# Preparing an encoder tail inside the last steps of the attention stage before it

**Trace summary.** How to read it: one execution, slowest core, us unless ns; L and a number is a source line. 1 busy time by engine, 2 the same in 40 slices (tenths; PEclk the granted TensorE clock), 3 DMA queues, 4 the chain that set the end, 5 groups by cost and what they waited for, 6 DMA issues and landing times. The chain is left out here.

```text
span 1329.1 us, 23544 instructions
## 1 busy us (share of the span) xinstructions
PE 1178.0 (89%) x7244; PEld 600.5 (45%) x7244; DVE 948.8 (71%) x2170; ACT 757.5 (57%) x1129; POOL 631.5 (48%) x464
## 2 busy tenths in 40 slices
PE   5599999999999999999999929999569999999995
PEld 2133333333333333333233206777437767677674
DVE  2588888888888888888888715555267877877852
ACT  2266666667566766666665515555246756656651
POOL 4165656665566656566655425554101333233242
PEclk9999999999999999999999968999779999999998
DMA  4916526553654375347524022221322232223110
GB/s 107 151 42 114 95 95 102 95 101 93 113 87 99 82 134 87 92 89 132 87 80 59 24 76 72 82 85 64 95 80 96 76 107 87 79 95 99 60 48 25
DMA packets 88187, 115.83 MB, mean 87 GB/s; under 512 B 9664, under 2 KB 61248, under 8 KB 88128
## 3 DMA queue, kind: packets, MB, share of 16 engines
q1 hardware_dynamic: 88128, 115.12, 38.5%
HBM read 81.54 MB, written 33.55 MB: 87 GB/s over the span
## 5 line engine op out<-in xcount | busy, mean ns | idle before, releaser
L296 POOL TENSOR_TENSOR masked_f<-probs_f,maskT_f 128x1024 f32<-128x1024 f32 x128 | 272.5, 2129 | 277.1 <-DVE masked_f L516 110.0
L485 DVE TENSOR_REDUCE row_max_f<-nat_ps_f 128x1 f32<-128x512 f32 x512 | 327.1, 683 | 81.6 <-PE nat_ps_f L676 79.1
L390 ACT ACTIVATE probs_f<-st_ps_f 128x1024 f32<-128x1024 f32 x256 | 251.2, 1023 | 85.9 <-PE st_ps_f L689 84.6
L676 PE MATMUL nat_ps_f<-k_stack_f,q_stack_f 96*128 96x512 bf16 x512 | 169.5, 395 | 39.9 <-DVE row_max_f L485 18.0
L516 DVE TENSOR_TENSOR masked_f<-probs_f,maskT_f 128x1024 f32<-128x1024 f32 x128 | 171.9, 1343 | 5.7 <-issue 3.4
L706 PE MATMUL out_ps_f<-masked_f,v_stat_f 128*32 128x512 f32 x1024 | 141.9, 604 | 3.0 <-POOL masked_f L296 3.0
L706 PE MATMUL out_ps_f<-probs_f,v_stat_f 128*32 128x512 f32 x1024 | 137.2, 608 | 0.5
L676 PEld LDWEIGHTS nat_ps_f<-k_stack_f,q_stack_f 96*128 96x128 bf16 x512 | 40.2, 98 | 215.4 <-DVE row_max_f L485 144.3
L689 PE MATMUL st_ps_f<-q_stack_f,k_stack_f 99*128 99x512 bf16 x512 | 135.3, 383 | 0.4
L1438 ACT ACTIVATE g_E<-g_tm,g_neg_top 128x512 f32<-128x512 f32 x128 | 90.6, 710 | 25.1 <-issue 12.1
L1599 DVE SCALAR_TENSOR_TENSOR g_tm<-g_a_ps,g_col,g_a 128x512 f32<-128x512 f32 x128 | 86.8, 741 | 25.3 <-ACT g_col L1425 16.9
(11 more groups left out here) (140 smaller groups left out, 1903.3 us busy)
## 6 DMA issues: line engine op xcount, KB each, us to landing
adj_in_f<-in_adj SPq DMA_DIRECT2D x16, 1024.0 KB, 5.1
g_neg<-neg SPq DMA_DIRECT2D x32, 512.0 KB, 3.4
part<-qk_part_f SPq DMA_DIRECT2D x16, 768.0 KB, 3.3
q_stack_f<-part SPq DMA_DIRECT2D x96, 128.0 KB, 6.3
k_stack_f<-part SPq DMA_DIRECT2D x96, 128.0 KB, 6.9
neg<-neg_out_f SPq DMA_DIRECT2D x16, 512.0 KB, 11.0
x_in_f<-in_x SPq DMA_DIRECT2D x16, 256.0 KB, 2.8
attn<-attn_sb_f SPq DMA_DIRECT2D x16, 256.0 KB, 2.1
```

Of the source, the lines that this page charges most:

```text
L296: nc.gpsimd.tensor_tensor(masked[:, u % 2, 2:4, :], probs[:, u % 2, 2:4, :], maskT[p][:, 0, u % CH, :].rearrange("p (a n) -> p a n", a=1). ...
L390: nc.scalar.activation(probs[:, u % 2, 2 * pair:2 * pair + 2, :], st_ps[:, 2 * pair:2 * pair + 2, :], ACT.Exp, scale=SCALE).then_inc(exp_d ...
L485: nc.vector.tensor_reduce(row_max[:, g, k // 2, c:c + 1], nat_ps[:, j, :], AX_X, ALU.max).then_inc(nat_used, 1)
L676: nc.tensor.matmul(nat_ps[:, j, :], q_stack[p][0:KROWS, h, c * P:(c + 1) * P], k_stack[p][0:KROWS, h, :], start=True, stop=True).then_inc( ...
```

**Old kernel.**

| | before |
|---|---|
| median of 3 runs | 1329.77 us (1329.73 to 1330.39) |
| profiled execution, own time | 1330.88 us |
| its span | 1329.1 us |
| PE busy | 1178.0 us (89%) |
| DVE / ACT / POOL busy | 948.8 / 757.5 / 631.5 us |
| granted TensorE clock, mean | 0.972 |
| DMA `attn<-attn_sb_f`, issue to landing, median | 2.1 us |
| DMA `x_in_f<-in_x`, issue to landing, median | 2.8 us |

**Reference program.**

```python
scores = jnp.einsum('bhid,bhjd->bhij', q, k) / np.sqrt(dh)
attn = jax.nn.softmax(scores, axis=-1)
for r in range(Wv.shape[0]):
    v_r = (src @ Wv[r] + bv[r]).reshape(Bb, Nn, h, dh).transpose(0, 2, 1, 3)
    mask = (adj_matrix == r)[:, None]
    out = out + jnp.einsum('bhij,bhjd->bhid', attn * mask, v_r)
attn_out = out.transpose(0, 2, 1, 3).reshape(Bb, Nn, Dm) @ Wo + bo
x = _ln(src + attn_out, g1, beta1)
ff = jax.nn.gelu(x @ W1 + b1, approximate=False) @ W2 + b2
return _ln(x + ff, g2, beta2)
# the second layer, a graph attention encoder, reads this
```

**Change tried.** The tail's weights and bias columns are loaded in the last but one step of `attention` into tiles that outlive it. In the last step the inputs and attention outputs of batches 0 and 1 are loaded into the then free adjacency tile. After the loop VectorE adds them and makes both layer norms (roots on GpSimd), TensorE transposes the first and ScalarE scales it. The count for the flag is made in the same phase. The tail starts with these done; SyncE raises its semaphores to match, and its first load is that of batch 2.

```diff
 def attention(...):
+        late = adj_in[:].rearrange("p c n -> p (c n)").bitcast(F32).rearrange("p (k c d) -> p k c d", k=4, d=D)
+        x_bo, res = (qk[:, i].rearrange("p (c d) -> p c d", d=D) for i in range(2))
+        z_first = qk_rest[:, 0].rearrange("p (c d) -> p c d", d=D)
+        norm0 = LayerNorm(ctx, sems, nc, f"a{tag}", consts["neg_half"])
...
+            def load_ahead():
+                bo, W1, b1, W2, b2, g1, beta1, g2, beta2 = ahead["weights"]
+                sp.dma_start(ahead["bo_rows"][:], bo.partition_broadcast(P)).then_inc(ahead_in, 16)
+                with nc.allow_non_contiguous_dma(reason="columns of biases"):
+                    for k, vec in enumerate((g1, beta1, g2, beta2, b2)):
+                        sp.dma_start(ahead["cols"][:, k:k + 1], vec.rearrange("(p a) -> p a", a=1)).then_inc(ahead_in, 16)
+                    sp.dma_start(ahead["b1_col"][:], b1.rearrange("(f p) -> p f", p=P)).then_inc(ahead_in, 16)
+                feed_forward_loads(sp, ahead["w1"], ahead["w2"], W1, W2, ahead_in)
+
+            def load_late():
+                after(adj_cast, B * CASTS)
+                if not general:
+                    after(dist_ready, B)
+                after(attn_stored, 16 * 3)
+                for n in range(2):
+                    sp.dma_start(late[:, 2 * n], x[n].rearrange("(c p) d -> p c d", p=P)).then_inc(late_in, 16)
+                    sp.dma_start(late[:, 2 * n + 1], attn_dram[n]).then_inc(late_in, 16)
+
             def step(b, p, first=False, last=False, b2=True, b3=True):
                 if not first:
                     store_attn(b - 1)
+                if last:
+                    load_late()
+                elif not b2:
+                    load_ahead()
...
             store_attn(B - 1)
+            after(ahead_in, 16 * 9)
...
             batches(pool, step)
+            nc.gpsimd.memset(consts["neg_half"][:], -0.5).then_inc(half_ready, 1)
+            pool.wait_ge(ahead_in, 16 * 9)
+            nc.gpsimd.tensor_tensor(ahead["beta1_b2"][:], ahead["cols"][:, 1:2], ahead["cols"][:, 4:5], ALU.add).then_inc(bias_ready, 1)
+            pool.wait_ge(half_ready, 1)
+            for n in range(2):
+                norm0.take_root(pool, n)
...
             take_attn(B - 1)
+            act.wait_ge(z_turned, 1)
+            act.wait_ge(bias_ready, 1)
+            for dst, bias in ((ahead["yT"], ahead["cols"][:, 1:2]), (ahead["yT_b2"], ahead["beta1_b2"][:, 0:1])):
+                nc.scalar.activation(dst[:], st_ps[:, 0, :], ACT.Identity, scale=ahead["cols"][:, 0:1], bias=bias).then_inc(yT_ready, 1)
...
+            def add_inputs(n):
+                dve.wait_ge(late_in, 16 * 4)
+                dve.wait_ge(ahead_in, 16 * 9)
+                dve.wait_ge(parts_ready, B)
+                if n:
+                    dve.wait_ge(z_ready, n)
+                nc.vector.tensor_tensor(x_bo, late[:, 2 * n], ahead["bo_rows"][:].rearrange("p (a d) -> p a d", a=1).broadcast_to([P, CH, D]),
+                                        ALU.add).then_inc(x_bo_ready, 1)
+                dve.wait_ge(x_bo_ready, n + 1)
+                nc.vector.tensor_tensor(res, x_bo, late[:, 2 * n + 1], ALU.add).then_inc(res_ready, 1)
+                dve.wait_ge(res_ready, n + 1)
+                norm0.take_stats(dve, n, res, z_ready)
+
             batches(dve, step)
+            if not general:
+                dve.wait_ge(dist_used, B)
+                nc.vector.memset(ones[:], 1.0).then_inc(ones_ready, 1)
+                nc.vector.tensor_scalar(other[:], consts["dist_max"][:], 0.25 * CH * N, None, ALU.is_gt).then_inc(other_ready, 1)
+            add_inputs(0)
             normalise(B - 1, 1)
+            norm0.normalise(dve, 0, res, z_first, z_ready)
+            add_inputs(1)
+            if not general:
+                dve.wait_ge(counted, 1)
+                nc.vector.tensor_copy(flag[:], nat_ps[0:1, 0, 0:1]).then_inc(flag_ready, 1)
+            norm0.normalise(dve, 1, res, ahead["z1_ahead"], z_ready)
+            if not general:
+                dve.wait_ge(flag_ready, 1)
...
             for r in range(R):
                 gather(B - 1, q, UNITS - 1, r)
+            if not general:
+                pe.wait_ge(ones_ready, 1)
+                pe.wait_ge(other_ready, 1)
+                nc.tensor.matmul(nat_ps[0:1, 0, 0:1], other[:], ones[:], start=True, stop=True).then_inc(counted, 1)
             pe.wait_ge(norm_ready, B * HG - 1)
             turn_out(B - 1, 1)
             turn_back(B - 1)
             project_out(B - 1)
+            pe.wait_ge(z_ready, 1)
+            for c in range(CH):
+                last = nc.tensor.transpose(st_ps[:, 0, c * P:(c + 1) * P], z_first[:, c, :], ident_f[:])
+            last.then_inc(z_turned, 1)
...
 def encoder_tail(...):
-            load(0, 0)
-            sp.dma_start(bo_rows[:], bo.partition_broadcast(P)).then_inc(bo_in, 16)
+            for semaphore in (x_bo_ready, res_ready, z1_ready, norm1.stats_done, norm1.aggr_done, norm1.var_done, norm1.inv_done):
+                sp.sem_inc(semaphore, 2)
+            for semaphore in (z1_turned, yT_ready, yT_b2_ready):
+                sp.sem_inc(semaphore, 1)
             for p in range(2):
+                sp.sem_inc(loaded[p], 32)
                 sp.sem_inc(h_stored[p], 16)
-            with nc.allow_non_contiguous_dma(reason="columns of biases"):
...
-            feed_forward_loads(sp, w1_sb, w2_sb, W1, W2, w_in)
-            load(1, 1)
-            after(res_ready, 1)
             load(2, 0)
...
-            add_inputs(0, 0, 0)
-            pool.wait_ge(w_in, 16 * 8)
-            nc.gpsimd.tensor_tensor(beta1_b2[:], cols[:, 1:2], cols[:, 4:5], ALU.add).then_inc(bias_ready, 1)
-            pool.wait_ge(half_ready, 1)
-            norm1.take_root(pool, 0)
-            add_inputs(1, 1, 0)
-            norm1.take_root(pool, 1)
...
-            take_y(0, 0)
...
-                turn(z1, z1_ps, z1_turned)
+                turn(z1_first if isinstance(n, int) and n == 1 else z1, z1_ps, z1_turned)
...
-            turn_z1(0)
-            pe.wait_ge(w_in, 16 * 8)
...
-            for n in range(2):
-                measure_first(n)
-                apply_first(n)
...
 def program(...):
-        check_adj(nc, consts, flag)
```

More of the change, by code:

```diff
@@ L51, in phase, with attention @@
     nc.all_engine_barrier()
-def attention(nc, B, x, adj, weights, attn_dram, neg_dram, part_dram, consts, general):
+def attention(nc, B, x, adj, weights, attn_dram, neg_dram, part_dram, consts, ahead, flag, general):
     tag = "g" if general else "f"
@@ L114, in attention @@
         attn_sb = sb("attn_sb", [P, CH, D], F32)
+        late = adj_in[:].rearrange("p c n -> p (c n)").bitcast(F32).rearrange("p (k c d) -> p k c d", k=4, d=D)
+        x_bo, res = (qk[:, i].rearrange("p (c d) -> p c d", d=D) for i in range(2))
+        z_first = qk_rest[:, 0].rearrange("p (c d) -> p c d", d=D)
+        norm0 = LayerNorm(ctx, sems, nc, f"a{tag}", consts["neg_half"])
+        ones, other = sb("ones", [P, 1], F32), sb("other", [P, 1], F32)
         def bank(name):
@@ L124, in attention @@
         miscb = misc[:].bitcast(BF16)
+        ahead_in, late_in, bias_ready = sem("ahead_in"), sem("late_in"), sem("bias_ready")
+        half_ready, ones_ready, other_ready, counted, flag_ready = (
+            sem("half_ready"), sem("ones_ready"), sem("other_ready"), sem("counted"), sem("flag_ready"))
+        x_bo_ready, res_ready, z_ready, z_turned, yT_ready = (
+            sem("x_bo_ready"), sem("res_ready"), sem("z_ready"), sem("z_turned"), sem("yT_ready"))
         w_in, wv_in, waits_passed = sem("w_in"), sem("wv_in"), sem("waits_passed")
@@ L935, in normalise, with encoder_tail @@
         last.then_inc(applied, 1)
-def encoder_tail(nc, B, x, attn_dram, weights, h_dram, consts):
-    bo, W1, b1, W2, b2, g1, beta1, g2, beta2 = weights
-    F = W1.shape[1]
+def encoder_tail(nc, B, x, attn_dram, F, h_dram, consts, ahead):
     FC = F // P
-    ident_f = consts["ident_f"]
+    ident_f, neg_half = consts["ident_f"], consts["neg_half"]
+    w1_sb, w2_sb, bo_rows, cols, b1_col, beta1_b2 = (ahead[k] for k in ("w1", "w2", "bo_rows", "cols", "b1_col", "beta1_b2"))
+    yT, z1_first = ahead["yT"], ahead["z1_ahead"]
     with phase(nc) as (ctx, sems):
@@ L954, in sem @@
             return sems.new(name)
[L956 to L960, removed]
         x_in = [sb(f"t_x{p}", [P, CH, D]) for p in range(2)]
@@ L965, in encoder_tail @@
         z1, z2 = sb("t_z1", [P, CH, D]), sb("t_z2", [P, CH, D])
-        yT = sb("t_yT", [P, N])
-        yT_b2 = [sb(f"t_yT_b2{p}", [P, N]) for p in range(2)]
+        yT_b2 = [ahead["yT_b2"], sb("t_yT_b21", [P, N])]
         gT = [sb(f"t_gT{p}", [P, FC, N]) for p in range(2)]
         hT = [sb(f"t_hT{p}", [P, N]) for p in range(2)]
-        neg_half = sb("t_neg_half", [P, CH])
         norm1, norm2 = LayerNorm(ctx, sems, nc, "t1", neg_half), LayerNorm(ctx, sems, nc, "t2", neg_half)
@@ L976, in encoder_tail @@
```

(37 more changed lines are left out.)

**Predicted.** No engine's work bounds the seam, 23 us of barriers, loads and one serial chain; batch 2's transposes, 16.4 to 18 us earlier, decide. So 17.2 us off 1329.8 gives 1312.6 us, range 1309.8 to 1315.6.

**Outcome.** Change in run time: -1.0%.

| | before | after |
|---|---|---|
| median | 1329.75 us | 1316.96 us |
| ratio, 95% interval | | 0.9898 [0.9869, 0.9928], that is 13.6 us less (9.6 to 17.4) |
| profiled execution, own time / span | 1330.88 / 1329.1 us | 1316.58 / 1314.7 us |
| granted TensorE clock, mean | 0.972 | 0.977 |

Faster, as forecast, but 4.4 us above the forecast of 1312.6 and 1.4 us above the range's upper end. One of the four executions fell in a slower state (1413.99 us at a granted clock of 0.839); the ratio, and the 13.6 us with it, leave it out. The other three took 1311.98, 1316.58 and 1317.34 us, and the interval of the saving, 9.6 to 17.4 us, still holds the 17.2 us of the forecast.

What follows compares the result with a forecast made beforehand.

Steps and rivals of the forecast that it cites:

- the serial chain taken off the start of the tail: Between attention's last copy and the first feed-forward matmul: 23 us of barriers, loads and serial small operations; earlier start reaches the end whole.
- where the tail begins for TensorE: After the branch: tail begins near 781.8 us, first feed-forward matmul near 782.6, 16.6 us earlier.
- its baseline: Tail's start in the kernel before: batch 2's transposes at 810.98 us, from which 16.4 to 18 us were taken off.
- batch 2, as the forecast had it: Tail's start: batch 2's load, landed 785.5 to 787, first sum 1.3 us and chain 6.3 us decide; transposes at 793 to 794.6.
- The attention phase's end: End of attention: VectorE free at 773.1, then norms and batch 1's chain, to near 779.4 us, a loss of 1 us.
- The clock: First feed-forward in the tail: faster clock, 3.7 us where it took 6.1; counted as nothing, since TensorE would wait for batch 2.
- The feared lower clock in the later tail: Tail's 150 us: TensorE, no longer resting 21 us, granted a lower clock; 12% more time there gives about 1331 us; slower 0.02.

**Why the time fell by 13.6 us and not by 17.2.**

**The main cause of the gain is the serial chain taken off the start of the tail.** Before, the tail's first feed-forward matmul came 23.5 us after attention's last copy, behind loads, two sums, statistics, root, norm, transposes and scaling; after, 10.1 us. With the weights' loads and the count moved alone, the kernel took 4.1 us less (2.5 to 5.7) of the whole change's 13.6; at the seam, by the start of batch 2's transposes counted from attention's last mask multiplication, that part is worth 2.5 us of 14.4. So some 9.5 us by the times, and 11.9 us by the marks, come from the first two batches' inputs and norms being made beside attention's last projection, which itself ended only 0.3 us later. The forecast had this mechanism right.

**The forecast's step that failed was where the tail begins for TensorE.** It put the cost of the branch for that engine at nothing: it took the tail's first instruction on GpSimd, 0.5 us behind the branch, for the start of every engine and put the first feed-forward matmul near 782.6 us. It came at 786.62. A branch jumps over the general attention, by a count of the built program about 2,400 instructions on TensorE, 1,300 on VectorE and 350 on ScalarE, and TensorE's branch record lasts 3.71 us; GpSimd and SyncE, with 91 and 182 instructions to jump over, go on within 1 us. With the jumped-over body cut to one instruction per engine, the short jump, the record lasts 0.22 us, the first matmul comes 0.94 us after the branch's start in place of 3.77, and the kernel took 1310.9 us where the change alone took 1316.96 (of this, only some 1.5 us are shown to lie at the seam, see this part's last paragraph). From the last work of the attention phase, VectorE's norm of batch 1, to batch 2's transposes the forecast allowed 13.6 to 15.2 us. The changed kernel took 16.3, and with the short jump 14.6. So at these transposes the branch cost 1.7 us of the 3.2 us by which the forecast's middle was missed; the other 1.4 us are the phase's own later end, below. The Trainium skill, page "Runtime: NRT & Kernel Launch", section "Instruction fetch mechanics", says that a taken branch whose target lies outside the blocks already held stops the engine until the target's block is fetched; the trace agrees, with 16 KB and 8 KB packets on the instruction queues from 783.68 to 785.2 us, the first 0.8 us behind the branch's start, and none in that stretch with the short jump; the branch's record ends at 786.56. The page gives no price; 3.5 us is this case's.

**That cost was not new, and the forecast had part of it in its baseline.** With the short jump the kernel before took 3.3 us less (1.7 to 4.8), and its transposes of batch 2 came 1.6 us earlier after the mask multiplication. Its TensorE branch record was 3.90 us long, and SyncE's issue of one load took 1.81 us in place of 0.51. The forecast subtracted a time without this cost from a measured 810.98 us that held it. Change and short jump add up: 0.9898 [0.9869, 0.9928] for one, 0.9975 [0.9964, 0.9987] for the other, 0.9864 [0.9844, 0.9884] for both, where the product would be 0.9873.

**Was it batch 2, as the forecast had it?** It said that the load of batch 2, then its sums and norm, would decide, with transposes at 793 to 794.6 us; they came at 797.05. Batch 2 was normalised at 795.96 and TensorE was free only at 797.05. With batch 2 loaded in attention's last step and the jump left long, it was normalised 2.3 us sooner and transposed no sooner (28.9 us after the last mask multiplication against 29.0; 1313.96 us, ratio 0.9891 [0.9866, 0.9916] against 0.9898 [0.9869, 0.9928]). With the short jump as well, the transposes came 2.4 us sooner. So TensorE's start decided, and batch 2 was ready 1.1 us before it. With the short jump and the late load, batch 2 decided, as forecast (normalised at 27.5 us after the mask multiplication, transposed at 27.5).

**The attention phase's end** was put near 779.4 us and came at 780.77. Of these 1.4 us, 0.5 had come about before the last mask multiplication. Another 0.3 us are that multiplication itself, 2.42 us instead of 2.12, with VectorE's two new additions running beside it, and 0.3 us the sums, statistics and norm of batch 1 (5.5 us, where the forecast estimated 5.2); the rest is pauses between. VectorE's second addition took 2.49 us beside the multiplication and 0.69 us without it:

```profile
767.85 0.68 DVE L662 TENSOR_TENSOR qk_f<-adj_in_f,t_bo_rows 128x512 f32<-128x512 f32 x1
768.08 2.42 POOL L332 TENSOR_TENSOR masked_f<-probs_f,maskT_f 128x1024 f32<-128x1024 f32 x1 [1.31 <-PE out_ps_f L780]
768.56 2.49 DVE L665 TENSOR_TENSOR qk_f<-qk_f,adj_in_f 128x512 f32<-128x512 f32 x1
...
776.01 0.69 DVE L665 TENSOR_TENSOR qk_f<-qk_f,adj_in_f 128x512 f32<-128x512 f32 x1
```

The Trainium skill, page "SBUF — State Buffer", section "Who interferes with whom", says that a VectorE instruction with two inputs in SBUF contends with a GpSimd instruction that reads SBUF. The pair of rows for the same line, 2.49 and 0.69 us, agrees.

**The clock** was named as a saving and rightly not counted. The first pass took 5.45 us against 6.10 before, not the 3.70 of full clock: of the four stretches below, the pause has a mean granted clock of 0.66 and the first pass 0.67, so it began at the lower of the two levels (1.2 and 2.4 GHz). Kernel after; the columns are the stretch, its length, busy us of TensorE, weight loads, VectorE, ScalarE and GpSimd, the granted clock, the DMA share and GB/s.

```profile
768.08:776.88 8.80, 4.69 (x38) 2.55 (x30) 7.51 (x19) 1.58 (x3) 4.27 (x5) 1.00 0.01 2
776.88:786.62 9.74, 0.02 (x2) 0.01 (x1) 2.26 (x13) 1.55 (x3) 1.20 (x2) 0.66 0.20 56
786.62:792.07 5.45, 5.45 (x10) 2.38 (x11) 0.95 (x5) 3.34 (x4) 2.53 (x2) 0.67 0.55 157
793.52:797.22 3.70, 3.70 (x10) 1.74 (x11) 1.98 (x4) 2.67 (x4) 2.70 (x3) 1.00 0.10 39
```

Five matmuls without use before the phase's end, on the kernel with short jump and batch 2 early, moved the fall of the clock but not the time (1310.79 us against 1311.66). The feared lower clock in the later tail did not come: its steady stretch of 113 us has a granted clock of 1.00 before and after.

**What the short jump is worth, and what stays open.** By the ratios it takes 4.5 us off the changed kernel. From the last mask multiplication to the end the two profiles differ by 4.4 us (546.6 and 542.2), but only 1.5 us of this stand at batch 2's transposes, and no more than that through the steady tail. The rest arises in the graph attention encoder, in two passes of eight matmuls that ran longer at the lower clock. The changed kernel:

```profile
975.85 6.40 PE L1569 MATMUL g_f_ps<-g_E,g_whs 128*128 128x512 f32 x8 [5.10 <-POOL g_whs L1419]
...
1277.61 5.40 PE L1602 MATMUL g_f_ps<-g_yT,g_w_ff 128*128 128x512 f32 x8 [1.54 <-ACT g_yT_b L1499]
```

And with the short jump:

```profile
971.75 5.16 PE L1569 MATMUL g_f_ps<-g_E,g_whs 128*128 128x512 f32 x8 [5.10 <-POOL g_whs L1419]
...
1272.27 3.89 PE L1602 MATMUL g_f_ps<-g_yT,g_w_ff 128*128 128x512 f32 x8 [1.54 <-ACT g_yT_b L1499]
```

These are 1.2 and 1.5 us; the mean granted clock was 0.57 against 0.71 in the first of the two passes and 0.68 against 1.00 in the last. Neither follows the jump in the other profiles. The first of the two took 6.3 to 6.8 us in all of them, short jump or long. The last took 5.40 us in the kernel before, in the changed kernel and in the changed kernel with batch 2 loaded early, but 3.89 us in the kernel with only the weights and the count moved, whose jump is long too. So 1.5 us are shown for the short jump after the change and 1.6 us before it; that it also causes the other 2 to 3 us of the times isn't shown. With one profile of each kernel it can't be told from the falls of the clock that differ from run to run. The profile with the weights and the count alone differs from the one before in that last pass too, 3.89 against 5.40 us, so 2.5 us is the better figure for its seam than 4.1. Nor was the change run on the same chip as the short jump.

**What to carry to other kernels.**

Before moving work off the start of a phase, look up when each engine's own first instruction can run there; a phase boundary with a branch over much code has another start for each engine, and the branch's record on TensorE tells it (3.9 us here, in the profile before the change). When such a cost is in the baseline, subtract it from both sides or from neither. Work that fills one engine's idle time still has to be checked against what another engine does at that moment: a two-input addition on VectorE beside a GpSimd multiplication took 3.6 times its usual time. The addition had slack here; the multiplication, 0.3 us longer, moved attention's last copy by 0.3 us. And before a difference in total time is put down to an edit, look whether it arises where the edit acts: of 4.4 us here, 2.7 us arose 190 us and more behind it, where the granted clock differed.

**What the runs showed that I had not expected.**

- A branch over unused code cost TensorE, VectorE and ScalarE 3.7 to 4.3 us before their next instruction, against 0.2 to 0.9 us with a short body. Without the unused code the kernel before took 0.25% [0.13%, 0.36%] less; 1.6 us, or 0.12%, of this are shown at the seam.
- The granted clock fell to half between 4.0 and 16.2 us after the last mask multiplication, depending on the run. Where it fell early, the last projection's eight matmuls took 2.07 us against 1.16, and the last copy came 1.6 to 1.9 us later.
